# First feed-forward in units of two batches, 512 columns a bank, with normalisation on ScalarE

**Trace summary.** How to read it: one execution, slowest core, us unless ns; L and a number is a source line. 1 busy time by engine, 2 the same in 40 slices (tenths; PEclk the granted TensorE clock), 3 DMA queues, 4 the chain that set the end, 5 groups by cost and what they waited for, 6 DMA issues and landing times. The chain is left out here.

```text
span 2350.9 us, 45451 instructions
## 1 busy us (share of the span) xinstructions
PE 1924.0 (82%) x13714; PEld 1634.0 (70%) x13714; DVE 1716.2 (73%) x3976; ACT 1128.9 (48%) x2974; POOL 989.1 (42%) x1141
## 2 busy tenths in 40 slices
PE   3998557657888699999988999458889688888997
PEld 2776456645666499999975666358888466658996
DVE  1555899977999755556548888567777599977775
ACT  2332466654666533333325666333333366655554
POOL 0000122223666434444435565367776366642221
PEclk8999698887999899999999999769999899998998
DMA  5000000002000000000010000000000100000002
GB/s 170 1 0 18 1 1 0 0 1 68 1 0 0 18 1 1 0 0 0 0 38 1 0 0 0 19 1 0 0 0 1 36 1 0 0 1 1 0 0 72
DMA packets 27291, 26.60 MB, mean 11 GB/s; under 512 B 2545, under 2 KB 26437, under 8 KB 27205
## 3 DMA queue, kind: packets, MB, share of 16 engines
q1 hardware_dynamic: 27205, 25.54, 3.5%
HBM read 21.34 MB, written 4.19 MB: 11 GB/s over the span
## 5 line engine op out<-in xcount | busy, mean ns | idle before, releaser
L1346 POOL TENSOR_TENSOR L_prob<-L_raw,L_inv 128x512 f32<-128x512 f32 x192 | 204.4, 1064 | 292.2 <-DVE L_inv L1162 292.2
L1735 POOL TENSOR_TENSOR L1f_hid_lo<-L1f_hid,L1f_hid_hi 128x256 fp32r<-128x256 f32 x160 | 117.8, 741 | 221.3 <-ACT L1f_hid_hi L1696 221.3
L84 PE MATMUL ps<-L1f_xt_hi,L1f_w_hi 128*128 128x256 f32 x640 | 185.1, 289 | 0.3 <-DVE L1f_w_lo L1381 0.3
L1260 ACT ACTIVATE L_pt<-ps 128x512 f32<-128x512 f32 x192 | 114.7, 597 | 143.2 <-PE ps L999 139.1
L1690 ACT ACTIVATE L1f_gate<-ps 128x256 f32<-128x256 f32 x160 | 61.5, 384 | 250.8 <-PE ps L84 250.8
L84 PE MATMUL ps<-L1f_xt_hi,L1f_w_lo 128*128 128x256 f32 x640 | 180.9, 283 | 0.0
L84 PE MATMUL ps<-L1f_xt_lo,L1f_w_hi 128*128 128x256 f32 x640 | 180.9, 283 | 0.0
L1145 DVE TENSOR_REDUCE L_neg_max<-ps 128x8 f32<-128x616 f32 x192 | 152.5, 794 | 34.9 <-PE ps L983 33.8
L1614 DVE TENSOR_TENSOR L1f_hid<-L1f_gate,ps 128x256 f32<-128x256 f32 x160 | 67.2, 420 | 140.6 <-ACT L1f_gate L1690 140.6
L84 PE MATMUL ps<-L3f_xt_hi,L3f_w_hi 128*128 128x256 f32 x512 | 149.6, 292 | 5.5 <-DVE L3f_w_lo L1381 5.5
L1967 ACT ACTIVATE L3f_act<-ps,expert_b 128x256 f32<-128x256 f32 x256 | 107.3, 470 | 91.7 <-PE ps L84 90.7
(11 more groups left out here) (344 smaller groups left out, 6784.3 us busy)
## 6 DMA issues: line engine op xcount, KB each, us to landing
x_resid<-in_x SPq DMA_DIRECT2D x1, 4096.0 KB, 17.2
out_x<-x_resid SPq DMA_DIRECT2D x1, 4096.0 KB, 13.5
w_ffn<-in_w_t SPq DMA_DIRECT2D x2, 1024.0 KB, 8.9
w_ffn<-in_expert_w SPq DMA_DIRECT2D x2, 1024.0 KB, 6.5
ctx_t<-in_ctx_t SPq DMA_DIRECT2D x1, 1232.0 KB, 5.7
L0x_hq_tok<-in_ctx SPq DMA_DIRECT2D x1, 1232.0 KB
w_att<-in_W_qv SPq DMA_DIRECT2D x1, 1024.0 KB, 5.6
w_ffn<-in_experts_gate SPq DMA_DIRECT2D x2, 512.0 KB, 4.5
```

The lines of the kernel that those rows point to most:

```text
L84: last = pe.matmul(out, lhs[a], rhs[b], start=start and i == 0, stop=stop and i == 2)
L1260: a.activation(pt[:, m, :, t * P:(t + 1) * P], c.ps[:, PT_BANK + n % 2, :].rearrange("p (i s) -> p i s", i=NP), ACT.Copy).then_inc(pt_done, 1)
L1346: g_.tensor_tensor(prob[:, n, 0:HC * C64].rearrange("p (h s) -> p h s", s=C64), src[:, :, 0:C64], by.broadcast_to([P, HC, C64]), ALU.mult)
L1735: g.tensor_tensor(hid_s[1][:, r, :], hid[:, r, :], hid_s[0][:, r, :].bitcast(F32), ALU.subtract).then_inc(hid_lo_done, 1)
```

**Timings so far.**

| what | value |
|---|---|
| median of 3 runs | 2353.97 us |
| the profiled execution | 2352.73 us, span 2350.9 us, mean granted clock of TensorE 0.934 |
| busy over the whole span | PE 82%, PEld 70%, DVE 73%, ACT 48%, POOL 42% |
| first feed-forward, hidden values | convolution taps from 251 us to 509 us, last rows of the layer near 525 us |
| busy, 330 to 370 us | PE 27.45, DVE 38.89, ACT 26.89, POOL 10.93 of 40 us |

**Task.**

```python
def act_quant(x):
    scale = 127.0 / jnp.clip(jnp.max(jnp.abs(x), axis=-1, keepdims=True), 1e-05)
    return jnp.clip(jnp.round(x * scale), -128, 127) / scale
...
h = bit_linear(x, w1)                                   # 256 -> 1024, act_quant on x, ternary w1
h = depthwise_conv1d(h.transpose(0, 2, 1), conv_w, conv_b)   # 3 taps along the tokens of one batch
h = h.transpose(0, 2, 1)
h = jax.nn.silu(h)
return bit_linear(h, w2)                                # 1024 -> 256, act_quant on h, ternary w2
```

**Modification.** A step now handles a unit of two batches, so there are 8 units in place of 16 batches. The hidden matmuls, the centre, the taps and the silu each cover 512 columns. `turn_h`, `amax_h`, `round_h`, `magic_off`, `back`, `keep_back` and `out` work on 128 tokens as before, four times a unit, once in each quarter `k` of a step. The normalisation (`xn`) and the first half of the input's rounding (`round_x`) are ScalarE's; the second half (`scale_x`) is GpSimd's. The input is normalised, rounded and transposed in two halves per unit. The order of the work inside a step is new on all engines.

```diff
     with eng.Fori(1, last // 2) as j:
         for par in range(2):
             step(j * 2 + par, par)
-    for b in range(last, B + tail):
+    for b in range(last, count + tail):
         step(b, b % 2)
...
     J = HID // P
+    NP = B // 2
+    S4, TP = 2 * S, 2 * TB
...
-        norm = Norm(core, name, ctx)
+        def there(b):
+            return not isinstance(b, int) or 0 <= b < NP
+
+        norm = Norm(core, name, ctx, on_act=True)
...
+        xt = [sb("xt_hi", [P, 2, KC, S4], F32R), sb("xt_lo", [P, 2, KC, S4], F32R)]
+        hid = sb("hid", [P, 2, J, S4])
+        ham, hs, hf = (sb(n, [P, 2, TP]) for n in ("h_amax", "h_scale", "h_unit"))
+        hm = sb("h_magic", [P, 2, HID])
+        hq = sb("hq", [P, 2, HID], BF16)
+        hqt = sb("hqt", [P, 2, J, P], BF16)
...
-            def turn(b, p):
-                pe.wait_ge(x_steps, upto(b, FS))
-                if exists(b - 3):
-                    pe.wait_ge(hqt_done, upto(b - 3, TB))
-                norm.pe_turn(pe, b, p, F_BANK)
+            def turn(b, i):
+
+                if i == 0 and there(b - 3):
+                    pe.wait_ge(hqt_done, upto(b - 3, TP))
+                elif i == 1 and there(b - 2):
+                    pe.wait_ge(hqt_done, upto(b - 2, TP, 2))
+                elif i == 1 or b >= 1:
+                    pe.wait_ge(xt_lo_done, 2 * b + i)
+                pe.wait_ge(x_scaled, upto(2 * b + i, TB))
+                norm.pe_turn(pe, 2 * b + i, i, F_BANK)
             def hidden(b, p, j):
                 if j == 0:
-                    pe.wait_ge(xt_lo_done, upto(b, 1))
+                    pe.wait_ge(xt_lo_done, upto(b, 2))
                 before(pe, taps, b, 2 * J, tap(j, 1), 8)
                 for k in range(KC):
                     for i in range(2):
-                        last = pe.matmul(c.ps[:, C_BANK[j % 4], 0:S],
+                        last = pe.matmul(c.ps[:, C_BANK[j % 4], :],
                                          w1[:, k, j * P:(j + 1) * P], xt[i][:, p, k, :],
...
             def step(b, p):
                 f, q, e = b + 1, 1 - p, b - 1
                 for k in range(J // 2):
-                    if exists(b):
+                    if k % 2 == 1 and there(f):
+                        turn(f, k // 2)
+                    if there(b):
                         hidden(b, p, 2 * k)
                         hidden(b, p, 2 * k + 1)
-                    if k == 0 and exists(e):
-                        turn_h(e, q, 0)
-                    if k == 1 and exists(b - 2):
-                        back(b - 2, 1)
-                        out(b - 2, 0)
-                    if k == 2:
-                        if exists(b - 2):
-                            out(b - 2, 1)
-                        if exists(e):
-                            turn_h(e, q, 1)
-                        if exists(f):
-                            turn(f, q)
-                    if k == 3 and exists(e):
-                        back(e, 0)
-
-            batches(pe, step, 1, 2)
+                    old, t = (b - 2, TP - 1) if k == 0 else (e, k - 1)
+                    if there(old):
+                        back(old, t)
+                    if there(e):
+                        turn_h(e, q, k)
+                    if there(old):
+                        out(old, t)
+
+            batches(pe, step, 1, 2, NP)
...
             v.memset(magic[:, :], MAGIC).then_inc(w_steps, 1)
+            norm.dve_stats(v, 0, 0)
...
-            def quantise_x(b, p):
-                v.wait_ge(norm.xn_done, upto(b, TB))
-                amax_steps(norm.xn[:, p, :, :], am[:, p, :], sx[:, p, :], fx[:, p, :], 0, x_steps,
-                           lambda k: upto(b, FS, k))
-                v.wait_ge(x_steps, upto(b, FS, AM))
-                for t in range(TB):
-                    xn = norm.xn[:, p, t, :]
-                    v.tensor_scalar(xn, xn, sx[:, p, t:t + 1], MAGIC, ALU.mult, ALU.add).then_inc(x_steps, 1)
-                for t in range(TB):
-                    xn = norm.xn[:, p, t, :]
-                    v.wait_ge(x_steps, upto(b, FS, AM + t + 1))
-                    v.tensor_scalar(xn, xn, MAGIC, fx[:, p, t:t + 1], ALU.subtract, ALU.mult).then_inc(x_steps, 1)
-
-            def xt_low(b, p):
-                v.wait_ge(xt_hi_done, upto(b, 1))
+            def size_x(b, i):
+                v.wait_ge(norm.xn_done, upto(2 * b + i, TB))
+                amax_steps(norm.xn[:, i, :, :], am[:, i, :], sx[:, i, :], fx[:, i, :], 0, x_steps,
+                           lambda k: upto(2 * b + i, AM, k))
+
...
                 pair = (2 * k, 2 * k + 1)
+
+                def views(j):
+                    return (a.rearrange("p (n s) -> p n s", n=2) for a in (c.ps[:, C_BANK[j % 4], :], hid[:, p, j, :]))
                 for j in pair:
                     v.wait_ge(centred, upto(b, J, j + 1))
-                    h, y = c.ps[:, C_BANK[j % 4], 0:S], hid[:, p, j, :]
-                    v.scalar_tensor_tensor(y[:, 1:S], h[:, 0:S - 1], c.conv_w[:, j, 0:1], y[:, 1:S], ALU.mult, ALU.add).then_inc(taps, 1)
+                    h, y = views(j)
+                    v.scalar_tensor_tensor(y[:, :, 1:S], h[:, :, 0:S - 1], c.conv_w[:, j, 0:1], y[:, :, 1:S], ALU.mult, ALU.add).then_inc(taps, 1)
...
             def step(b, p):
                 f, q, e = b + 1, 1 - p, b - 1
-                if exists(b):
+                if there(b):
                     conv(b, p, 0)
-                if exists(f):
-                    norm.dve_stats(v, f, q)
-                if exists(e):
+                if there(f):
+                    size_x(f, 0)
+                if there(e):
                     amax_h(e, q, 0)
-                if exists(b):
+
+                if there(b):
                     conv(b, p, 1)
-                if exists(f):
-                    norm.dve_xn(v, f, q, lambda v: v.wait_ge(norm.turned, upto(e, 1)))
-                    quantise_x(f, q)
-                if exists(b):
+                if there(f):
+                    xt_low(f, q, 0)
+                    norm.dve_stats(v, 2 * f + 1, 1)
+                if there(b - 2):
+                    add_y(b - 2, p, 2)
+                    add_y(b - 2, p, 3)
+                if there(e):
+                    amax_h(e, q, 1)
+
+                if there(b):
                     conv(b, p, 2)
-                if exists(f):
-                    xt_low(f, q)
-                if exists(e):
-                    amax_h(e, q, 1)
-                if exists(b - 2):
-                    add_y(b - 2, p, 0)
-                    add_y(b - 2, p, 1)
-                if exists(b):
+                if there(f):
+                    size_x(f, 1)
+                if there(e):
+                    amax_h(e, q, 2)
+
+                if there(e):
+                    add_y(e, q, 0)
+                    add_y(e, q, 1)
+                if there(b):
                     conv(b, p, 3)
-
-            batches(v, step, 1, 2)
+                if there(f):
+                    xt_low(f, q, 1)
+                if there(f + 1):
+                    norm.dve_stats(v, 2 * f + 2, 0)
+                if there(e):
+                    amax_h(e, q, 3)
+
+            batches(v, step, 1, 2, NP)
...
+            def xn(b, i):
+                norm.act_xn(a, 2 * b + i, i, lambda a: a.wait_ge(norm.turned, upto(2 * b + i - 2, 1)))
+
+            def round_x(b, i):
+                a.wait_ge(x_steps, upto(2 * b + i, AM))
+                for t in range(TB):
+                    a.activation(norm.xn[:, i, t, :], norm.xn[:, i, t, :], ACT.Identity, scale=sx[:, i, t:t + 1],
+                                 bias=magic[:, :]).then_inc(x_rounded, 1)
+
...
             def step(b, p):
                 f, q, e = b + 1, 1 - p, b - 1
                 for k in range(J // 2):
-                    if exists(b) and k > 0:
+                    if there(b) and k > 0:
                         centre(b, p, 2 * k)
                         centre(b, p, 2 * k + 1)
                         silu(b, p, 2 * k - 2)
                         silu(b, p, 2 * k - 1)
-                    if k == 1:
-                        if exists(e):
-                            round_h(e, q, 0)
-                        if exists(b - 2):
-                            keep_back(b - 2, 1)
-                    if k == 2 and exists(f):
-                        a.wait_ge(norm.turned, upto(f, 1))
-                        if second(f):
-                            a.wait_ge(h_banked, upto(e, J))
-                        a.activation(xt[0][:, q, :, :], c.ps[:, F_BANK, :].rearrange("p (k s) -> p k s", k=KC),
-                                     ACT.Copy).then_inc(xt_hi_done, 1)
-                    if k == 3 and exists(e):
-                        round_h(e, q, 1)
-                if exists(f):
+                    if k % 2 == 1 and there(f):
+                        x_high(f, q, k // 2)
+                    old, t = (b - 2, TP - 1) if k == 0 else (e, k - 1)
+                    if there(old):
+                        keep_back(old, t)
```

(134 more changed lines are left out.)

**Predicted.** VectorE, busy 39.06 of 40 us, was taken as the bound; 24 us work plus 11.3 waits made 35.4 a unit against 33.3, 17 us over eight units, plus some 10 for filling and draining: 2380 us, between 2335 and 2410.

**Outcome.** Run time went up by 3.6%.

The changed kernel takes 2439.31 us (median of four runs, 2436.27 to 2440.45) against 2353.52 us: a ratio of 1.036, 95% interval 1.034 to 1.038, or 86 us more. The profiled execution's span is 2434.6 us.

What follows compares the result with a forecast made beforehand.

Steps and rivals of the forecast that it cites:

- the sum: First feed-forward, per unit: 24 us of work plus 11.3 us of waits, about 35.4 us against 33.3 for two batches.
- Work: VectorE, per unit of two batches: about 24 us left after normalisation, rounding passes and half the taps' number go.
- Waits for the centre: VectorE before each quarter's taps: 8 us, 1.4 and 2.8 a unit, less 0.9 us filled; 11.3 us.
- Ends: Filling and draining the pipeline in units twice as long, four token tiles in series at the end: some 10 us more.
- other work was to fill: VectorE: adding rows to x was to fill 0.9 us of one wait.
- ScalarE's list: Centre behind round_h idles VectorE four times a unit, 8 us; two normalisations in two quarters add 1.4 us.
- the input's transposes on TensorE: In two quarters they precede the hidden matmuls and wait for GpSimd's scale_x: some 1.4 us later each, 2.8 us.
- The opposite case: Half the waits hidden, ScalarE ahead and transposes in time: unit 30 us, kernel about 2335 us; faster by over 0.2%: 0.24.
- The other suspects: Experiments' rivals: A, wide 512-column forms cost it; B, normalisation and rounding on ScalarE and GpSimd do; no chances given.

**Why the prediction was right in its direction and wrong in its size.**

**The main cause.** The changed kernel is 86 us slower because, in its lists, the hidden matmuls and the centre of a quarter stand behind the previous quarter's chain of rounding and transposes, so that VectorE stands idle before every quarter's taps. With those two issued one quarter earlier on both engines, and nothing else altered, the kernel took 2361.9 us in place of 2439.3, and VectorE's wait for the centre over four units fell from 55.8 to 3.2 us. TensorE's granted clock rose with it, from 0.80 to 0.92; how much of the 77 us came by way of the clock no run separates.

**What was right.** The forecast was that VectorE's own work would fall to about 24 us per unit of two batches, that the time would still rise because the new order makes it wait, and that the unit would end dearer than two batches before. VectorE's busy time is 24.7 us a unit, its waits 16.1 us, and the unit takes 41.4 us where two batches took 33.5.

**The step that failed: the sum.** It had 11.3 us of waits a unit, hence 35.4 us a unit, 17 us more for the layer's middle (from the first centre to the last tap) and 10 us more for its two ends: 2380 us. Measured are 53 us for the middle and 35 us for the ends: the forecast was 36 us short for the one and 25 us for the other. The mechanism held; the waits of the middle and the ends were too small in the sum. Term by term, per unit:

- Work 24.7 us, forecast 24.
- Waits for the centre 14.0 us, forecast 11.3. Two normalisations on ScalarE take 1.08 us, forecast 0.7; and in the two quarters with the input's transposes the second centre of a pair comes late again, by 0.96 us in the one that was followed in the trace, since TensorE's hidden matmuls come every 0.43 us at the lower clock. That second wait was not in the sum.
- Waits before `amax_h` 2.1 us, forecast none. `turn_h` stands behind `back`, which in two quarters waits for the input's low part because both use one PSUM bank; this loop was not followed to its end. Gaps too small to sort make up the remaining 0.6 us.
- Ends 35 us, forecast 10. Behind the last tap four tiles go through `turn_h`, `amax_h`, `round_h`, `magic_off` and `back` in series, 7.8 us each (their `round_h` start at 584.39, 592.15, 599.92 and 607.68 us), where two did before, 5.9 us apart: 23 us more. Of these, 6 us pass before the first of the four (10.1 us after the last tap in place of 3.7, since a tile of the unit before still goes first) and 17 us between the first and the last. The forecast's 10 us are two more rounds of a little over 5 us, with nothing left for the start; and the rounds themselves grew, from 5.9 to 7.8 us. In the changed list the next tile's `turn_h` stands behind `back`, which waits for `magic_off` (`turn_h` at 588.44, `back` at 587.62 us); before, it started ahead of it (515.99 against 516.87 us). It also took 1.91 in place of 1.04 us there, at TensorE's lower clock. No run separates the two. In front 12 us more pass before the first centre: the first hidden matmul waits for both halves of the unit's input. With the normalisation moved alone this start came 3.7 us later than before, with units of two alone 8.4 us, which add up to the 12.1 us seen.

**The order on ScalarE was given the larger part; alone it is worth nothing.** Of 12.2 us of waits a unit (0.9 us of which other work was to fill), the forecast put 9.4 down to ScalarE's list (the centre behind `round_h` and the normalisation) and 2.8 to the input's transposes on TensorE. With ScalarE's order alone mended the kernel took 2441.3 us, no better than 2439.3: the centres then wait for hidden matmuls that TensorE's list holds back, and `round_h` waits for the centres. With only the input's transposes moved behind the hidden matmuls on TensorE it took 2396.5 us, and a unit 36.5 in place of 41.4 us: 4.9 us, not 2.8. The rule that fits all runs is that of a loop through the lists of several engines, which a swap on one of them need not shorten.

**The opposite case**, that half of the waits would be hidden and the kernel end near 2335 us, did not come about. Even with nearly all waits for the centre gone the kernel stayed 7 us slower than before, because the ends cost 36 us and eight units at 30.1 us gain only 27.

**The other suspects.** With normalisation and rounding put back on VectorE, in units of two, the kernel took 2417.3 us: 22 of 86 us. Moved alone, with single batches, they made it 0.2% faster. Neither is the main cause.

The Trainium skill, "Perfetto Trace Analysis", section "Identifying the Most-Contended Engine", says to find the engine with the highest occupancy and optimise it first. Here that engine was VectorE at 98%, the change took a quarter of its work, and the time rose by 3.6%: the rule names where the time is spent, not what an order built around that engine costs when it is rewritten.

**What to carry to other kernels.**

Before work is taken off the bound engine, write down for each of its instructions what the other engines must have done since its previous one, and follow that through their in-order lists until it closes into a loop; where the longest loop is longer than the busy sum, the loop is the new period (here 41.4 us a unit against 24.7). Issue what feeds the bound engine one stage ahead on every engine in the loop, since a swap on one of them may only move the wait. Longer units also lengthen what stands before the first and after the last of them: 35 us here, of which 3.7 us come with the moved normalisation rather than with the length, and more than the 27 us that the better order gained in between.

**What the runs showed of the hardware that was not expected.**

VectorE's normalisation of 128x256 took 1.053 us on average in the kernel before and 0.406 us in the run that put the same instruction back in the new order. Before, its two instructions could run beside GpSimd's `magic_off` (in one case 385.29 to 387.60 us beside 385.56 to 387.45 us); the longest took 2.08 us. With the normalisation put back on VectorE, in units of two, GpSimd was idle there in the case looked at (`magic_off` ended at 394.08 us, the pair started at 396.11 us), and the longest of all 32 took 0.412 us. The Trainium skill, "SBUF — State Buffer", section "SBUF: two separate sides", says that a GpSimd instruction and a VectorE instruction in a mode that uses two ports lock a shared pair of ports for the whole instruction, whichever starts first, and the other one stands still. The two traces agree with that; in which mode VectorE's instruction ran, no run here shows. By that reading some 2.6 us of the 6.5 us a unit that the change took off VectorE were such waiting, by estimate (4 x 0.65 us).

The poorer order also ran TensorE slower. Over four steady units of the changed kernel, and of the one with hidden matmuls and centre a quarter earlier, the granted clock (third column from the end) was 0.80 and 0.92 for the same matmuls:

```profile
349.00:515.00 166.00, 99.66 (x544) 77.04 (x544) 98.69 (x225) 95.08 (x137) 46.40 (x56) 0.80 0.00 0
...
325.00:446.00 121.00, 82.18 (x549) 63.60 (x547) 99.16 (x229) 94.45 (x138) 46.43 (x56) 0.92 0.00 0
```

Eight transposes of `turn_h` took 1.04 us at the higher level (2.4 GHz, granted 1.00) and 1.92 us at the lower one (1.2 GHz, granted 0.50), and in the changed kernel they lie on the loop, so the waits lengthen themselves. In the quarter from 390.92 to 403.21 us the clock fell near 392.7 us, after TensorE had waited 2.41 us for the input's transposes and started on the hidden matmuls and rose again near 402.7 us, with TensorE going from `back` and `turn_h` through `out` into the next hidden matmuls. In a later quarter of the same kind all hidden matmuls ran at the higher level (474.86 to 486.07 us), and it took 11.2 us in place of 12.3. By that pair, an estimate, the hidden matmuls' lower clock costs about 1 us in such a quarter, of which a unit has two. No run holds the order and changes the clock alone.
